# Routing inside the last rounds and the gathered attention, and value products next to the sixteen-head scores

### Which function is being tuned?

```python
# x: (32, 512, 256) float32
x = layernorm(x + attention16(x))        # q, k, v, o with low-rank additions; 16 heads of 16
x = layernorm(x + ffn(x))

def ffn(x):                              # per sequence of 512 tokens
    light = local_attn(ln(x))            # windows of 64, 8 heads of 64
    sq, iq = route(x, rt_q, 128)         # 128 query tokens
    skv, ikv = route(x, rt_kv, 256)      # 256 key/value tokens
    heavy = heavy_attn(x[iq], x[ikv], skv, ...) * sq[..., None]
    out = broadcast(null_q); out[iq] = heavy
    return out + light

def route(x, token, k):
    s = x @ token; b = -s
    for _ in range(50):
        a = log(min(k * 9 / 8, 512)) - logsumexp(s + b)
        b = -relu(s + a)
    scores = exp(s + a + b)
    return top_k(scores, k)              # the score handed on is scores + (1 - scores)
```

### What was edited?

- A routing iteration becomes one VectorE operation on exponentials taken once per block of ten iterations, with a sum that it accumulates itself; ScalarE takes one exponential and one logarithm per block instead of one of each per iteration.
- Routing and selection are cut into 125 turns. For sequences 0 to 29 they run inside rounds 30 (19 turns), 31 (64) and 32 (42). For sequences 30 and 31 they run in the gathered attention, five turns per sequence, each ahead of VectorE's taking of a gathering, oT, q or k tile; two transposes ("sl") bring the late slots in.
- The block between the two stages is gone: the loads and splits of its weights move into round 32, the load and split of the first normed sequence, the index rows and the first slots' transposes into round 33. The buffers of these lie over those of the sixteen-head attention.
- In the rounds, the value products of the previous step are issued at place 0 of a step instead of place 1, directly behind the sixteen-head scores, and two of the local value products (O 0 and O 1) move one place later, directly behind them.

```diff
             if step in (0, 4):
                 names += [f"S {4 * p + step // 2}", f"S {4 * p + step // 2 + 1}"]
-            if step == 1 and p > 1:
+            if step == 2 and p > 1:
                 names.append(f"O {p - 2}")
...
-ROUTE_FROM = 24
-
-
-def turns(step):
-
-    first, last = (max(0, (at_ - ROUTE_FROM) * ITERS // (64 - ROUTE_FROM)) for at_ in (step, step + 1))
-    return range(first, last)
+EARLY = NB - 2
+SPAN = 10
+BLOCKS = 5
+TURNS = ITERS - 1 + BLOCKS
+HALVES = 2 * (NKV // 8)
+ALL_TURNS = TURNS + 1 + HALVES + 6
+LATE_TILES = (("ga", 1), ("oT", 0), ("q", 0), ("k", 0), ("k", 1))
+
+
+def turns(has, step):
+
+    if "route" in has:
+        return range((step - 27) // 2, (step - 27) // 2 + 1) if step >= 27 and step % 2 else range(0)
+    if "top" in has:
+        return range(19 + step, 20 + step)
+    if "slots" in has:
+        return range(83 + step, min(84 + step, ALL_TURNS))
+    return range(0)
+
+
+def late_turns(p, has, tile):
+
+    if "turn" not in has or tile not in LATE_TILES:
+        return range(0)
+    first = len(LATE_TILES) * (p - 1) + LATE_TILES.index(tile)
+    return range(first, min(first + 1, ALL_TURNS))
...
-    ("T 7 heads", "O 6 heads", "v 1 gather", "O 7 heads"),
+    ("T 7 heads", "O 6 heads", "v 1 gather", "O 7 heads", "sl 0 late", "sl 1 late"),
...
+        def route_turn(dve, link, g, j):
+
+            b, t = divmod(j, SPAN + 1)
+            if j < TURNS and t == 0:
+                if b == 0:
+                    dve.wait_ge(r_in, 32 * (g + 1))
+                    if g:
+                        dve.wait_ge(r_score, g)
+                    link(nc.vector.reduce_max(smax[:, :], s_r, AX.X))
+                    from_ = na1
+                else:
+                    dve.wait_ge(r_l, BLOCKS * g + b)
+                    link(nc.vector.tensor_tensor(na[:, :], ref[:, :], ln[:, :], ALU.add))
+                    from_ = na
+                link(nc.vector.tensor_tensor(ref[:, :], from_[:, :], smax[:, :], ALU.min))
+                nc.vector.tensor_scalar(over[:, :], from_[:, :], ref[:, 0:1], 20.0, ALU.subtract, ALU.min).then_inc(r_low, 1)
+                nc.vector.tensor_scalar(low, s_r, ref[:, 0:1], 20.0, ALU.subtract, ALU.min).then_inc(r_low, 1)
+            elif j < TURNS:
+                i = SPAN * b + t - 1
+                if t == 1:
+                    dve.wait_ge(r_e, 2 * (BLOCKS * g + b + 1))
+                else:
+                    dve.wait_ge(r_c, (ITERS - 1) * g + i)
+                nc.vector.scalar_tensor_tensor(out=junk_r, in0=low, scalar=cc[:, (t - 1) % 2:(t - 1) % 2 + 1],
+                                               in1=invk[:, 0:1].broadcast_to([R, S]), op0=ALU.min, op1=ALU.mult,
+                                               accum_out=cc[:, t % 2:t % 2 + 1]).then_inc(r_c, 1)
+            elif j == TURNS:
+                dve.wait_ge(r_l, BLOCKS * (g + 1))
+                link(nc.vector.tensor_tensor(na[:, :], ref[:, :], ln[:, :], ALU.add))
+                link(nc.vector.tensor_scalar(low, s_r, na[:, 0:1], 0.0, ALU.subtract, ALU.min))
+                dve.sem_inc(r_key, 1)
+                link(nc.vector.scalar_tensor_tensor(out=key, in0=low, scalar=-2.98e-8, in1=low, op0=ALU.is_lt, op1=ALU.mult))
+                link(nc.vector.tensor_scalar(work[0], key, LOWEST, None, ALU.max))
+                link(nc.vector.tensor_copy(key, work[0]))
+            elif j <= TURNS + HALVES:
+                h = j - TURNS - 1
+                n = h // 2 % 2
+                if h:
+                    dve.wait_ge(r_top, HALVES * g + h)
+                if h == 2 * (NQ // 8):
+                    link(nc.vector.tensor_copy(thr[0:NB, :], top[0:NB, 1, 7:8]))
+                if h % 2 == 0:
+                    nc.vector.max(top[:, n, :], work[n]).then_inc(r_top, 1)
+                else:
+                    nc.vector.match_replace(work[1 - n], top[:, n, :], work[n], NEG).then_inc(r_top, 1)
+            else:
+                part = j - TURNS - 1 - HALVES
+                if part == 0:
+                    dve.wait_ge(r_top, HALVES * (g + 1))
+                    link(nc.vector.tensor_copy(thr[NB:R, :], top[NB:R, 1, 7:8]))
+                    link(nc.vector.memset(one, 1.0))
+                    link(nc.vector.tensor_scalar(gt, key, thr[:, 0:1], None, ALU.is_gt))
+                elif part == 1:
+                    link(nc.vector.tensor_scalar(eq, key, thr[:, 0:1], None, ALU.is_equal))
+                    link(nc.vector.reduce_sum(cnt[:, :], gt, AX.X))
+                elif part == 2:
+                    link(nc.vector.tensor_tensor_scan(cum, one, eq, 0.0, ALU.mult, ALU.add))
+                    link(nc.vector.tensor_tensor(room[:, :], kk[:, :], cnt[:, :], ALU.subtract))
+                elif part == 3:
+                    link(nc.vector.scalar_tensor_tensor(out=mask, in0=cum, scalar=room[:, 0:1], in1=eq, op0=ALU.is_le, op1=ALU.mult))
+                    link(nc.vector.tensor_tensor(eq, mask, gt, ALU.add))
+                elif part == 4:
+                    link(nc.vector.tensor_tensor_scan(cum, one, eq, 0.0, ALU.mult, ALU.add))
+                    link(nc.vector.tensor_tensor(gt, cum, eq, ALU.mult))
+                else:
+                    if g:
+                        dve.wait_ge(r_end, 16)
+                    nc.vector.tensor_scalar(slot, gt, -1.0, None, ALU.add).then_inc(r_slot, 1)
+                    dve.wait_ge(r_score, g + 1)
+                    link(nc.vector.tensor_scalar(inv, score, -1.0, 1.0, ALU.mult, ALU.add))
+                    nc.vector.tensor_tensor(chosen, inv, score, ALU.add).then_inc(r_slot, 1)
+
+        def route_turn_act(act, g, j):
+
+            b, t = divmod(j, SPAN + 1)
+            if j < TURNS and t == 0:
+                act.wait_ge(r_low, 2 * (BLOCKS * g + b + 1))
+                nc.scalar.activation(low, low, ACT.Exp).then_inc(r_e, 1)
+                nc.scalar.activation(cc[:, 0:1], over[:, :], ACT.Exp).then_inc(r_e, 1)
+            elif j < TURNS and (t == SPAN or j == TURNS - 1):
+                act.wait_ge(r_c, (ITERS - 1) * g + min(SPAN * (b + 1), ITERS - 1))
+                nc.scalar.activation(ln[:, :], cc[:, t % 2:t % 2 + 1], ACT.Ln).then_inc(r_l, 1)
+            elif j == TURNS:
+                act.wait_ge(r_key, g + 1)
+                nc.scalar.activation(score, low, ACT.Exp).then_inc(r_score, 1)
...
+                            if "slots" in has:
+                                sp.wait_ge(s_s2, 32 * curs)
+                                sp.wait_ge(s_pv, 16 * curs)
+                                for to, from_ in zip([whq] + w_in, (h_q, h_k, h_v, h_out_w)):
+                                    sp.dma_start(to, from_.rearrange("(c p) e -> p c e", p=P)).then_inc(h_w, 16)
+                                sp.dma_start(null_col[:, :, 0:1], null_k.rearrange("(m h) (d a) -> (h d) m a", h=2, a=1),
+                                             allow_slow_non_contiguous=True).then_inc(h_w, 16)
+                                sp.dma_start(nv_b[:, :, 0:D2], null_v.rearrange("(a h) d -> a h d", a=1).broadcast_to([P, H2, D2])).then_inc(h_w, 16)
+                                sp.dma_start(nq_b, null_q.rearrange("(a e) -> a e", a=1).broadcast_to([P, E])).then_inc(h_w, 16)
+                            if "tail" in has and "prev" not in has:
+                                sp.wait_ge(r_slot, 1)
+                                sp.dma_start(slot_d, slot).then_inc(r_end, 16)
+                                sp.wait_ge(h_wlo, 3)
+                                for n in range(2):
+                                    sp.dma_start(norm[:, n, :, :].rearrange("p t e -> p (t e)"),
+                                                 seq(norm_d, n).rearrange("a p e -> (a p) e")).then_inc(h_norm[n], 16)
...
+                                sp.wait_ge(r_zero, 1)
                                 for r in range(2):
-                                    sp.dma_start(s_r[r * NB:(r + 1) * NB, :],
-                                                 route_d[:, r * T:(r + 1) * T, :].rearrange("b t s -> b (t s)")).then_inc(r_in, 16)
+                                    sp.dma_start(s_r[r * NB:r * NB + EARLY, :],
+                                                 route_d[0:EARLY, r * T:(r + 1) * T, :].rearrange("b t s -> b (t s)")).then_inc(r_in, 16)
...
-                            def balance(i):
-
-                                act.wait_ge(r_t, 2 * i + 2)
-                                nc.scalar.activation(e_r, low, ACT.Exp, bias=nm[:, 0:1], accum_out=se[:, 0:1]).then_inc(r_e, 1)
-                                act.wait_ge(r_e, i + 1)
-                                nc.scalar.activation(ln[:, :], se[:, :], ACT.Ln).then_inc(r_l, 1)
...
-                            def balance(i):
-
-                                if i == 0:
-                                    dve.wait_ge(r_init, 6)
-                                    dve.wait_ge(r_in, 32)
-                                    link(nc.vector.reduce_max(smax[:, :], s_r, AX.X))
```

(71 more changed lines are left out.)

217 lines of the change are left out of this document (88 added, 129 removed).

### What does the profiler show before the change?

How to read it: one execution, slowest core, us unless ns; L and a number is a source line. 1 busy time by engine, 2 the same in 40 slices (tenths; PEclk the granted TensorE clock), 3 DMA queues, 4 the chain that set the end, 5 groups by cost and what they waited for, 6 DMA issues and landing times. The chain is left out here.

```text
span 4735.7 us, 76919 instructions
## 1 busy us (share of the span) xinstructions
PE 4325.6 (91%) x27192; PEld 2661.0 (56%) x27192; DVE 3183.9 (67%) x6303; ACT 2465.2 (52%) x5279; POOL 1299.3 (27%) x1367
## 2 busy tenths in 40 slices
PE   5899999999999999999999999999998439999998
PEld 2355555555555555555555555555554338888887
DVE  5666777766666667676666676776663566666665
ACT  1555555555555555555555555555555514444443
POOL 1122222222222222222222222222212114343443
PEclk7899999999999999999999999999999669999998
DMA  4211122211122212222111222211100011121221
GB/s 133 83 64 64 64 70 71 70 64 64 64 67 71 68 64 66 68 72 75 64 64 64 65 71 69 69 64 64 59 31 14 6 58 63 63 79 63 79 66 60
DMA packets 192662, 307.38 MB, mean 65 GB/s; under 512 B 40416, under 2 KB 80288, under 8 KB 192288
## 3 DMA queue, kind: packets, MB, share of 16 engines
q1 hardware_dynamic: 190352, 301.95, 19.5%
q10 hardware_dynamic: 1936, 0.53, 0.1%
HBM read 182.52 MB, written 117.70 MB: 63 GB/s over the span
## 5 line engine op out<-in xcount | busy, mean ns | idle before, releaser
L678 DVE TENSOR_REDUCE nmax<-PS 128x2 f32<-128x1024 f32 x1024 | 1250.0, 1223 | 527.2 <-PE PS L939 526.0
L562 ACT ACTIVATE probs<-PS 128x1024 f32<-128x1024 f32 x1024 | 1048.1, 1024 | 656.5 <-PE PS L924 655.9
L509 POOL TENSOR_TENSOR pl_own<-pl_own,recl 128x768 f32<-128x768 f32 x192 | 281.6, 1466 | 1105.7 <-DVE recl L742 1105.7
L789 PE MATMUL PS<-probs,vx 128*17 128x512 f32 x4096 | 544.8, 604 | 0.0
L924 PE MATMUL PS<-qs,ks 50*128 50x512 f32 x2048 | 516.7, 500 | 15.3 <-ACT probs L562 12.4
L939 PE MATMUL PS<-ks,qs 48*128 48x512 f32 x2048 | 442.9, 428 | 53.0 <-DVE nmax L678 33.9
L541 ACT ACTIVATE pl_own<-PS,nml 128x256 f32<-128x256 f32 (+1 forms) x768 | 336.7, 449 | 116.8 <-DVE nml L687 59.8
L924 PEld LDWEIGHTS PS<-qs,ks 50*128 50x128 f32 x2048 | 193.8, 184 | 324.5 <-issue 237.4
L1238 ACT ACTIVATE ph<-PS,nmh 128x257 f32<-128x257 f32 x256 | 118.3, 475 | 313.8 <-DVE nmh L1269 313.8
L886 PEld LDWEIGHTS PS<-ident,pl_own 128*128 128x128 f32 x1344 | 142.7, 142 | 234.4 <-ACT xn L541 94.8
L939 PEld LDWEIGHTS PS<-ks,qs 48*128 48x128 f32 x2048 | 198.2, 189 | 126.0 <-DVE nmax L678 85.3
(11 more groups left out here) (232 smaller groups left out, 8936.5 us busy)
## 6 DMA issues: line engine op xcount, KB each, us to landing
parts_d<-parts SPq DMA_DIRECT2D x256, 256.0 KB, 2.0
qs<-parts_d SPq DMA_DIRECT2D x768, 64.0 KB, 2.2
ks<-parts_d SPq DMA_DIRECT2D x768, 64.0 KB, 2.2
xT_s<-in_xT_dram SPq DMA_DIRECT2D x32, 512.0 KB, 3.8
xn<-in_x_dram SPq DMA_DIRECT2D x32, 512.0 KB, 4.0
norm_d<-xn SPq DMA_DIRECT2D x32, 512.0 KB, 2.6
light_d<-x SPq DMA_DIRECT2D x32, 512.0 KB, 3.5
norm<-norm_d SPq DMA_DIRECT2D x32, 512.0 KB, 4.8
```

Source lines behind the costliest of these rows:

```text
L509: nc.gpsimd.tensor_tensor(wide, wide, recl[:, h, 0:3].rearrange("p (j a) -> p j a", a=1) .broadcast_to([P, 3, 2 * P]), ALU.mult).then_inc( ...
L562: nc.scalar.activation(probs[:, 2 * (n % 3):2 * (n % 3) + 2, :], PS[:, 2:4, :], ACT.Exp).then_inc(s_p, 1)
L678: nc.vector.reduce_max(top[:, u // 2 % 4, u % 2, :], PS[:, into:into + 2, :], AX.X, negate=True).then_inc(s_max, 1)
L789: ins = nc.tensor.matmul(PS[32 * r:32 * r + W1, PV_BANK, :], vx[par][:, t, 4 * hg + r, :], probs[:, 2 * ((32 * curs + 2 * m + r // 2) % 3) ...
```

### How long did it take before?

| what | value |
|---|---|
| median of three runs | 4730.23 us (4729.91 to 4734.87) |
| profiled execution | 4737.43 us, span 4735.7 us |
| TensorE busy | 4325.6 us (91%) |
| VectorE busy | 3183.9 us (67%) |
| ScalarE busy | 2465.2 us (52%) |
| GpSimd busy | 1299.3 us (27%) |
| mean granted TensorE clock | 0.965 of full speed |
| routing iterations | about 3680 to 3796 us of the span |
| token selection, each eight-largest and each replacement | 0.69 us and 0.67 us, 32 of each |

### What happened to the run time?

Run time went down by 2.3%.

The changed kernel takes 4624.09 us (median of four runs, 4618.80 to 4627.82) against 4730.07 us before: a ratio of 0.9773 with a 95% interval of 0.9756 to 0.9790, 106 us less. The forecast was 4616 us, in a range of 4570 to 4665.

The account below looks back on a forecast made before the run. TensorE was taken to bound both long stretches, with a hole between them. Gains of 107 (hole) and 32 (value products), less 5 (last rounds) and 20 (gathered attention), made 114 us, so 4616 us, range 4570 to 4665.

Parts of the forecast that it names:

- The hole: Between sixteen-head rounds and gathered attention, 3674–3866: cheaper iterations, moved routing and selection, and earlier loads take about 107 us off the path.
- the selection's stage: 3797–3866, selection alone with TensorE busy 5 of 69 us: should nearly vanish, leaving 6 us for barrier and small tiles.
- the iterations' stage: 3674–3797, 50 routing iterations beside local attention: the 123 us should need 75 to 90, so it gives 40 us.
- The value products: Sixteen-head rounds: moving them saves 0.19 us in nine steps a round, 54 us over 32 rounds; counted as 32.
- The last rounds: The last rounds take 83 turns of routing and selection, costing some 5 us of stalls.
- The gathered attention: 125 turns add 95 to 100 us of VectorE work, delaying reductions that feed the exponentials TensorE's transposes need; costs 20 us.

### Why was the prediction right, and where its terms were off?

The main cause of the gain is the filled hole between the sixteen-head rounds (one per sequence, 0 to 31, and two behind them) and the gathered attention. Round 32, in which 50 routing iterations went back and forth between VectorE and ScalarE, fell from 155.0 to 102.2 us, and the way from the last light store to the first final store, in which the selection had stood alone, from 137.3 to 73.3 us: 116.8 us together. With the routing changed and the value products left in their old order, the kernel took 4650.3 us against 4730 before, three quarters of the gain. No run separates what the cheaper iteration gave from what moving the routing and the selection gave.

**The hole (forecast 107 us, measured 116.8): right.** The forecast was that the selection's stage would nearly vanish (67 us with the loads) and the iterations' stage give 40. That the selection stood alone, with TensorE busy for 5 us in 69, could be read from the profile, and the way from the last light store to the first final store gave 64 us. Round 32 gave 53 instead of 40 us: it fell from 155.0 to 102.2 us with VectorE still busy for 73 us in it. TensorE's clock rose with it: the granted clock in the round was 0.66 before and 0.80 after.

**The value products (forecast 32 us, measured 29.6 over 27 rounds and 1.3 in the next): right in size, by a discount that was only guessed.** The change issues the value products directly behind the sixteen-head scores instead of between two plain tiles. The forecast read 0.19 us for each of nine steps of a round, 1.7 us a round, 54 us in all, and took off 22 for waits without naming them. In the program ten steps have a tile on either side, nine without the one whose second tile is the small transposition of row maxima. In one step the order saved 0.20 us between the second scores and the next step. A whole round gained 1.10 us: over 27 rounds TensorE's busy time fell by 26.4 us and its idle time only from 115.3 to 112.1. What was missing from the 1.7 us is for the larger part the clock. The 21 rounds with a full granted clock took 110.4 us against 112.0 before, a gain of 1.6 us, and the six with a granted clock of 0.97 or 0.98 took 2.5 us more than the 21 on average, 15 us together; the kernel before had one round of that length. Put back alone, the order cost only 26.2 us (4650.3 against 4624.1), since the last rounds lose less in the old order. In the step looked at, the second scores also started 0.45 us late, since they waited for VectorE's row maximum, of which the profile shows 0.28 us as idle time and counts the rest as busy; so what the order saves in one place can go into a wait in another. Summed over the 27 rounds the idle time ahead of the second scores rose from 11.0 to 31.9 us, and that ahead of the first scores from 2.1 to 8.0. In return those ahead of the transposes of the local probabilities fell from 17 to 0.5 us and ahead of the first local projection from 29 to 19. With the value products issued last instead of first, the number of changes of product kind the same, the kernel took 4723.0 us and TensorE waited 87.5 us for local probabilities. The forecast had priced the place of these products by the changeover alone; the runs show that they also cover the time in which another engine finishes an input.

**The last rounds (forecast 5 us, measured 27.5): this step failed.** The prediction said "the last rounds take 83 turns, some 5 us of stalls" with no row behind it. The turns are the pieces into which routing and selection were cut, each issued ahead of other VectorE work. Rounds 30 and 31, which hold 83 of them, rose from 106.1 and 99.3 to 117.5 and 115.4 us: TensorE's idle time in them by 16.8 us and its busy time, for the same products at a lower granted clock, by 10.7. Cutting the iterations to 16 columns gave back 9.5 us, leaving out ScalarE's part of the blocks 11.4 us, both together with the selection cut as well 20.5 us. So there are two causes at least, and neither alone is the larger part: VectorE's time, and ScalarE's part of each block of ten iterations, at whose start the in-order queues of both engines are tied together. How much the shorter selection gave of the 20.5 us is not separated. This is one such start in round 30 of the changed kernel, from the timeline of all engines (in brackets: how long the engine was idle just before, and what ended that):

```profile
3488.65 1.47 POOL L676 TENSOR_TENSOR pl_own<-pl_own,recl 128x768 f32<-128x768 f32 x1 [8.46 <-DVE recl L901]
...
3489.55 0.58 DVE L284 TENSOR_TENSOR na<-ref,ln 64x1 f32<-64x1 f32 x1 [0.25 <-DVE shift L810]
3490.08 0.40 POOL L679 TENSOR_TENSOR pl_own<-pl_own,recl 128x128 f32<-128x128 f32 x1
3490.16 0.32 DVE L286 TENSOR_TENSOR ref<-na,smax 64x1 f32<-64x1 f32 x1
3490.43 1.47 POOL L676 TENSOR_TENSOR pl_own<-pl_own,recl 128x768 f32<-128x768 f32 x1
...
3490.65 1.52 DVE L288 TENSOR_SCALAR xT_s<-xT_s,ref 64x512 f32<-64x512 f32 x1
...
3492.21 0.63 ACT L349 ACTIVATE xT_s<-xT_s 64x512 f32<-64x512 f32 x1 [3.50 <-DVE xT_s L288]
...
3492.84 1.00 ACT L722 ACTIVATE probs<-PS 128x1024 f32<-128x1024 f32 x1
...
3493.98 0.50 PE L1088 MATMUL PS<-qs,ks 50*128 50x512 f32 x2 [3.55 <-ACT probs L722]
```

ScalarE stands for 3.50 us until VectorE has reached the turn, its next large exponential comes late by that, and TensorE waits 3.55 us for it. The small operations are stretched as well: one on 64x1 takes 0.58 us and the one on 64x512 1.52 us beside GpSimd, against 0.15 and 0.47 us at the start of a block without GpSimd's multiplication beside it. In round 31 the granted clock fell from 0.97 to 0.87; with all these cuts it was 0.97 again. The order of the value products has a share too: with the old order the two rounds took 227.1 us, 5.2 us less in round 30 and 0.6 less in round 31. With all the cuts round 30 still took 5.9 us more than before; that part stays open.

**The gathered attention (forecast 20 us, measured 14.8): right.** The forecast was that 95 to 100 us more of VectorE work would delay the reductions that feed the exponentials, and TensorE behind them. TensorE's waits for these exponentials rose from 27.2 to 30.1 us; its idle time in all rose by 7.4 us and its busy time, for nearly the same products, by 7.4 as well. Without the 125 turns it took 775.5 us, as before, and the kernel 4608.0 us. The turns add 636.8 - 525.1 = 112 us of VectorE work, of which 13% came to the path. They are not equal: in nine sequences that carry nothing but eight-largest and replacement turns, the stores lay 25.9 us apart as before; the eleven with the iterations took 10.3 us more than before together; and the one with the scans and comparisons at the end took 30.9 instead of 26.2 us. An iteration and an eight-largest take about the same time where nothing holds them, but the iterations, with two inputs in SBUF (the memory on the chip that the engines work from), were stretched here (busy time, then mean ns of one):

```profile
L295 DVE SCALAR_TENSOR_TENSOR xT_s<-xT_s,cc,invk 64x512 f32<-64x512 f32 x45 | 57.7, 1283 | 0.0
L314 DVE MAX8 top<-vx 64x8 f32<-64x512 f32 x32 | 21.7, 677 | 0.0
```

An iteration took 1.28 us on average and up to 2.89, against 0.73 where nothing held it, and the eight-largest took 0.67 to 0.69 us every time. So the share of VectorE's idle time does not say what a turn costs; that this stretching is what came to the path is inferred from these rows, and no run tested it.

The sum came out 8 us from the median by luck in part: the hole gave 10 us more and the gathered attention cost 5 less than forecast, which made up for most of the 22 us that the last rounds cost more.

### What carries over to other kernels?

What work costs that is moved into an engine's idle time depends on the piece and on the place. Here single eight-largest and replacement operations cost nothing in the gathered attention; iterations with two SBUF inputs, beside a busy GpSimd, cost about 1 us a sequence; and in the last rounds both the plain VectorE time and the starts at which two in-order queues are tied together cost 9 to 11 us each. Such a cost is read from the queue that follows (who waits for the engine whose gap is filled) and from the engine beside it, not from the share of idle time. When products are reordered to save changeovers, look at what input they used to cover.

### What was not expected of the hardware?

Some of VectorE's small operations take far longer while GpSimd multiplies or subtracts tensors. Two cases from the gathered attention and the steady rounds of the changed kernel, VectorE and GpSimd from the timeline:

```profile
4431.52 2.13 DVE L329 TENSOR_TENSOR room<-kk,cnt 64x1 f32<-64x1 f32 x1
```

```profile
4430.49 3.14 POOL L1259 TENSOR_TENSOR qs<-probs,qs 128x1024 fp32r<-128x1024 f32 x1
```

```profile
3329.29 1.27 POOL L630 TENSOR_TENSOR parts<-qk,parts 128x512 fp32r<-128x512 f32 x1 [1.32 <-DMA parts_d<-parts]
3329.70 1.15 DVE L927 CUSTOM_DVE_ANT_0 qkl<-x,rt 128x256 f32<-128x256 f32 x1
```

A difference of 64 single numbers ends at 4433.65, GpSimd's subtraction at 4433.63. In the second case, the product and sum behind the routing scores ("routing sum", L927) ends 0.29 us after GpSimd. The routing sum takes 0.41 to 0.43 us when GpSimd is idle, 1.15 us here and up to 1.57; its mean over the rounds went from 616 to 855 ns with the new order, while that of the local split (xlT) fell from 1286 to 724, which goes with their other place against GpSimd's work. The Trainium skill, "SBUF — State Buffer", section "SBUF: two separate sides", says that GpSimd and a VectorE operation with two SBUF inputs, or in a mode that takes two ports, take turns at a shared pair of ports, each for a whole instruction; the common end times of the first case agree with it. A turn's price thus depends on GpSimd too.

The other is the clock. In round 31 of the changed kernel TensorE stood for 5.33 us ahead of the transposes of the local attention's input; the plain products that followed started 0.43 us apart, where those of a steady round start 0.23 us apart, which is the level of 1.2 against 2.4 GHz:

```profile
3547.32 1.94 PE L992 MATMUL PS<-ident,xn 128*128 128x128 f32 x8 [5.33 <-ACT xn L769]
...
3555.13 0.63 PE L225 MATMUL PS<-xlT,wl 128*128 128x512 f32 x1
3555.56 0.63 PE L226 MATMUL PS<-xlT,wl 128*128 128x512 f32 x1
```

So this stall was paid a second time, in slower products behind it. Not every pause is: in the round from 853 us TensorE was idle for 1.4 us within 10 us and its clock fell (granted 0.68 over these 10 us), and in the round behind it, at the same place, it was idle for 2.1 us within 10 us and kept a granted clock of 1.00. What decides between the two stays open; it is worth up to 3 us a round here.
